# Compressed attention logits: the sink in column 0, and reductions over the visible blocks only

**Trace summary.** How to read it: one execution, slowest core, us unless ns; L and a number is a source line. 1 busy time by engine, 2 the same in 40 slices (tenths; PEclk the granted TensorE clock), 3 DMA queues, 4 the chain that set the end, 5 groups by cost and what they waited for, 6 DMA issues and landing times.

```text
span 909.2 us, 16177 instructions
## 1 busy us (share of the span) xinstructions
PE 873.1 (96%) x4974; PEld 742.7 (82%) x4974; DVE 638.1 (70%) x1215; ACT 557.1 (61%) x1561; POOL 556.1 (61%) x772
## 2 busy tenths in 40 slices
PE   7999998999999999999999999999898999999995
PEld 7769776888888888888888888888786888888884
DVE  2664766898999989999999999998665432342313
ACT  2353456788888888788778788886546224224221
POOL 0352007899999999999989999996243222222222
PEclk9999999999999999999999999999999999999998
DMA  9997392132232251422322313401540020100101
GB/s 286 391 368 254 113 293 101 27 119 80 79 114 62 79 168 70 157 79 57 130 68 79 130 46 113 140 25 70 209 173 1 3 91 1 72 21 1 47 1 48
DMA packets 62650, 99.23 MB, mean 109 GB/s; under 512 B 15728, under 2 KB 43888, under 8 KB 59120
## 3 DMA queue, kind: packets, MB, share of 16 engines
q1 hardware_dynamic: 49168, 68.45, 23.1%
q10 hardware_dynamic: 13408, 29.81, 9.0%
HBM read 80.55 MB, written 26.35 MB: 118 GB/s over the span
## 4 chain that ended last, share of the span: by engine, by line
PE 74%; DVE 10%; ACT 6%; issue 5%; POOL 3%; DMA 1%; ACTq 1%; SPq 0%; DVEq 0%; POOLq 0%
PE banks L1050 32%; PE banks L1761 16%; PE banks L1723 8%; PE banks L817 4%; PE banks L1102 3%; PE banks L743 2%; PE banks L1077 2%; PE banks L797 2%; DVE pp L1327 1%; PE banks L733 1%; PE banks L1111 1%; DVE ws L1375 1%; DVE qn L1355 1%; DMA arena<-in_L_attn_h 1%; ACT prob L1241 1%
## 5 line engine op out<-in xcount | busy, mean ns | idle before, releaser
L1050 PE MATMUL banks<-fold,aoT 128*128 128x512 f32 x768 | 204.1, 401 | 0.1
L1904 POOL TENSOR_TENSOR gus<-arena,gus 128x512 fp32r<-128x512 f32 x43 | 65.0, 1512 | 172.3 <-ACT gus L1808 172.3
L1050 PEld LDWEIGHTS banks<-fold,aoT 128*128 128x128 f32 x768 | 136.0, 190 | 23.2 <-issue 0.5
L1871 DVE SCALAR_TENSOR_TENSOR arena<-banks,sg,arena 128x512 f32<-128x512 f32 x44 | 33.0, 751 | 128.8 <-ACT arena L1803 128.8
L1803 ACT ACTIVATE arena<-banks,sg 128x512 f32<-128x512 f32 x44 | 30.4, 691 | 121.9 <-PE banks L1761 121.8
L1459 POOL TENSOR_TENSOR both<-pp,kons 64x512 fp32r<-64x512 f32 x64 | 104.4, 1632 | 0.0
L1050 PE MATMUL banks<-k_st,qT 128*128 128x200 f32 (+7 forms) x768 | 103.4, 284 | 0.0
L1050 PEld LDWEIGHTS banks<-k_st,qT 128*128 128x128 f32 x768 | 92.8, 193 | 0.5 <-DVE qT L1346 0.5
L1723 PE MATMUL banks<-w_hi,gus 128*128 128x512 f32 x352 | 87.2, 390 | 1.9 <-DVE gus L1876 1.1
L1761 PE MATMUL banks<-hT_even,w_hi 128*128 128x512 f32 x338 | 82.0, 393 | 2.8 <-ACT hfull L1787 2.8
L1761 PE MATMUL banks<-hT_odd,w_hi 128*128 128x512 f32 x352 | 83.9, 390 | 0.0
(11 more groups left out here) (204 smaller groups left out, 1959.4 us busy)
## 6 DMA issues: line engine op xcount, KB each, us to landing
arena<-in_wq_blocks ACTq DMA_DIRECT2D x8, 1056.0 KB, 4.7
wq_words<-in_wq_blocks ACTq DMA_DIRECT2D x8, 1056.0 KB, 7.0
w_lo<-wq_words SPq DMA_DIRECT2D x11, 768.0 KB, 8.3
go_raw<-in_w_go SPq DMA_DIRECT2D x16, 512.0 KB, 5.2
k_st<-k_parts SPq DMA_DIRECT2D x32, 192.0 KB, 2.8
comp_raw<-in_w_comp SPq DMA_DIRECT2D x4, 1024.0 KB, 18.9
v_st<-v_parts SPq DMA_DIRECT2D x32, 128.0 KB, 2.5
x_t<-in_L_attn_h SPq DMA_DIRECT2D x32, 128.0 KB, 2.6
```

The costliest lines, as they stand in the source:

```text
L1050: last = pe.matmul(out, lhs[a], rhs[b], start=start and q == 0 and u == 0, stop=stop and q == n - 1 and u == 2)
L1871: dve.scalar_tensor_tensor(gu[:, n % 2], GU[2 * (n % 2) + 1][:], sg[:, 1, h:h + 1], gu[:, n % 2], ALU.mult, ALU.mult).then_inc(gued.sem, 1)
L1904: pool.tensor_tensor(gus[:, n % 2, 1], gu[:, n % 2], gus[:, n % 2, 0].bitcast(F32), ALU.subtract).then_inc(gu_lo.sem, 1)
```

**Timings so far.**

| | before |
|---|---|
| time, median of three runs | 912.0 us |
| the profiled execution's own time | 910.97 us |
| its span | 909.2 us |
| TensorE busy | 873.1 us (96%), 4974 matmuls |
| VectorE busy | 638.1 us (70%), 1215 instructions |
| ScalarE busy | 557.1 us (61%) |
| GpSimd busy | 556.1 us (61%) |
| chain that ended last: share on TensorE | 74% |
| the same: on VectorE | 10% |
| the same: on ScalarE | 6% |

**Computes.**

```python
nb = t // M                                            # 64 blocks
ck = rmsnorm(h.reshape(b, nb, M * HID) @ W_comp, k_norm_w)
valid = blk_end[None, :] < pos[:, None]
c_scores = jnp.einsum('bhtd,bnd->bhtn', q, ck) * scale
c_out = attend(c_scores, valid[None, None], sink, ck, 'bhtn,bnd->bhtd')
...
def attend(scores, mask, sink, v, sub):
    logits = jnp.where(mask, scores, jnp.float32(-1e+30))
    sink_col = jnp.broadcast_to(sink[None, :, None, None], (b, h, t, 1))
    probs = softmax(concatenate([logits, sink_col], axis=-1), axis=-1)[..., :-1]
    return jnp.einsum(sub, probs, v)
...
ao = c_out + sw_out                                    # then two projections
```

**Patch.** The sink's column of `logits` (and so of `cs`, the shifted copy that is exponentiated) moves from the end, column 64, to the front, column 0; the blocks stand in columns 1 to 64. With that the visible columns of a tile lie side by side: the sink and the first `g.blocks` blocks. VectorE's maximum and its sum read only these. The subtraction and the exponential still work on all 65 columns.

```diff
 def compressed_logits(g):
-    dve.scalar_tensor_tensor(logits[:, g.j, :, 0:g.blocks], S_COMP[:, :, 0:g.blocks], LENGTH * SCALE, mask,
+    dve.scalar_tensor_tensor(logits[:, g.j, :, 1:g.blocks + 1], S_COMP[:, :, 0:g.blocks], LENGTH * SCALE, mask,
                              ALU.mult, ALU.add).then_inc(s["c_log"], 1)
 def compressed_max(g):
-    dve.tensor_reduce(cmx[:, g.slot], logits[:, g.j], AX.X, ALU.max).then_inc(s["c_max"], 1)
+    dve.tensor_reduce(cmx[:, g.slot], logits[:, g.j, :, 0:g.blocks + 1], AX.X, ALU.max).then_inc(s["c_max"], 1)
 def compressed_sum(g):
-    dve.tensor_reduce(csm[:, g.slot], cs[:, g.slot], AX.X, ALU.add).then_inc(s["c_sum"], 1)
+    dve.tensor_reduce(csm[:, g.slot], cs[:, g.slot, :, 0:g.blocks + 1], AX.X, ALU.add).then_inc(s["c_sum"], 1)
 # before the steps
-for sums, sinks, at in ((logits, sinkb, NB), (prob, sink_e, P)):
+for sums, sinks, at in ((logits, sinkb, 0), (prob, sink_e, P)):
 def hide_blocks(g):
-        pool.memset(logits[:, g.j, :, PER:NB], NEVER).then_inc(s["c_wide"], 1)
+        pool.memset(logits[:, g.j, :, PER + 1:NB + 1], NEVER).then_inc(s["c_wide"], 1)
 def compressed_over_sum(g):
-    pool.tensor_tensor(pc[:, g.slot].rearrange("p (h n) -> p h n", h=HG), cs[:, g.slot, :, 0:NB],
+    pool.tensor_tensor(pc[:, g.slot].rearrange("p (h n) -> p h n", h=HG), cs[:, g.slot, :, 1:NB + 1],
                        crs[:, g.slot].unsqueeze(2).broadcast_to([P, HG, NB]), ALU.mult
 # GpSimd, before the steps
-pool.memset(logits[:, :, :, 0:NB], NEVER).then_inc(s["c_wide"], 1)
+pool.memset(logits[:, :, :, 1:NB + 1], NEVER).then_inc(s["c_wide"], 1)
```

**Forecast.** The prediction took TensorE to bound most of the attention, VectorE only where a batch begins. Of about 15 us less VectorE work, only about 3.5 us of TensorE's 7.8 us of waits would return: 908.5 us, range 903.5 to 913.

**After the run.** Run time went down by 0.78%.

The kernel takes 903.86 us (median of 6 runs, 901.82 to 905.1) against 910.59 us of the kernel before on the same chip (6 runs, 908.37 to 913.0): a ratio of 0.9922, with a 95% interval of 0.9903 to 0.9941. It is faster by about 6.7 us. The two profiled executions lie further apart, 909.2 and 900.2 us of span; TensorE's granted clock was 0.96 from 160 to 200 us in the one before and 1.00 in the one after, so sizes are taken from the timed runs and from single stretches.

The account below looks back on a forecast made before the run.

Parts of the forecast that it names:

- In most of the attention TensorE sets the pace: Attention, 200 to 240 us: TensorE busy 39.99 of 40 us, VectorE 35.84; the two change places only where a batch begins.
- The waits are 7.8 us in all, nothing more can be gained through them, somewhat less than half comes back: TensorE's waits for the query scaling, in 13 groups, mostly early in a batch: 7.8 us bounds the gain, about 3.5 expected.
- the chance of 0.61 for no change: Whole kernel: time within 0.5% of before, chance 0.61; faster by over 0.5% had 0.32, slower by over 0.5% 0.07.
- A shorter maximum brings TensorE's next step forward; the sum helps through the step that follows: VectorE's maximum precedes the query scaling that frees the query's bank; the sum comes after it. No separate sizes given.
- The sizes of the reductions: VectorE's maximum and sum: each saves 0.23 us in a batch's first tile, nothing in the eighth, 0.12 us on average.
- VectorE's instructions come at other moments beside GpSimd's: Strongest way to slower: 0.1 us in each of 64 groups where VectorE sets the pace, 6.4 us, time about 918 us.

**Why the prediction was wrong.**

**What made the kernel faster.** The shorter sum, and it alone: with the sum alone on the visible columns the kernel took 902.79 us (ratio 0.992, 0.9904 to 0.9936), with the maximum alone 909.78 (0.9995, 0.9986 to 1.0005). GpSimd cannot divide by the sum before its reciprocal comes; behind the division stands the rotation of the query, and where VectorE's 64x512 masking, with two SBUF inputs, starts behind that rotation (50 of 64 groups before), it ends 0.54 or 0.55 us after the rotation's end. So an earlier sum lets that masking end sooner (1010 to 936 ns on average), and with it come the merge, ScalarE's exponential, the window sum, the query scaling and TensorE's next query product, all sooner. Two runs carry this. With the sum short, but 8.1 us of idle reductions given to VectorE behind the reciprocal, the kernel still took 903.56 us (against 908.77 before; ratio 0.9945), so most of the gain is not VectorE's load. With the sum at full length, but the masking fed from a matmul bank and its masking left out, the kernel took 893.47 us (ratio 0.9838), with the instruction at 673 ns: GpSimd's lateness enters VectorE there. The effect can also turn round: with both reductions cut to 9 columns in every tile, the rotation came ahead of the masking in eight groups where it had come behind, and these steps took 0.13 to 0.26 us longer than in the changed kernel, though the kernel as a whole took 900.32 us.

**"In most of the attention TensorE sets the pace": wrong, and the dearest step.** It rested on 39.99 busy us of 40. But from 200 to 240 us steps still became shorter, and in the sixth tile of the first batch the mean step, from one query scaling to the next, fell from 7.65 to 7.56 us. The record of the values product ahead of the query product is 0.87 us long, while the query product can start 0.71 us after it (the shortest seen in the traces); so a wait of up to 0.16 us in a step looks busy. The Trainium skill says that matmul busy time is not a good measure of how close a kernel is to its limit (Perfetto Trace Analysis, "Identifying the Most-Contended Engine"); this case agrees: the windows show 39.99 and 40.00 busy us from 200 to 240 us, before and after, while the kernel became faster.

**"The waits are 7.8 us in all, nothing more can be gained through them, somewhat less than half comes back": the bound was wrong.** This is the step that gave the number. Over the whole attention the recorded waits of TensorE for the query scaling fell only from 9.6 to 8.3 us, while the time fell by 6.7. Measured from matmul to matmul, over 60 steps, the waits at this place were 17.1 us before and 12.9 after (12.9 with the sum alone shortened, 17.2 with the maximum alone, 6.2 with the masking fed from a matmul bank); so most of the fall is in waits that the matmul records cover. The term was about half of what came, 3.5 against 6.7 us, and the chance of 0.61 for no change rested on it. That 903.86 us still lies inside the range of 903.5 to 913 us is luck, since the way there was another.

**"A shorter maximum brings TensorE's next step forward; the sum helps through the step that follows": the roles were the wrong way round.** The maximum stands ahead of the query scaling in VectorE's order, but so does the window sum, which needs ScalarE's exponential; maximum and exponential ended at 433.67 and 433.68 us in the step that was read, and with the maximum alone shortened, VectorE's idle time before the window sum grew from 2.7 to 8.3 us. In that step it is 2.80 us from the end of the masking to the query scaling before and after the change. The sum, said to help only through the step that follows, brought all of the gain, through GpSimd. My first theory after the result, that both reductions lie on one loop of VectorE and GpSimd, fell on the same measurement.

**The sizes of the reductions were right.** 0.23 us less at 36 elements was expected; 424 fell to 191 and 192 ns, and at 132 elements 291 ns were left.

**"VectorE's instructions come at other moments beside GpSimd's", as the way to slower: the right place with the wrong sign.** The 1010 ns of the masking were not its own length: about a third of them was waiting behind GpSimd (it takes 680 to 690 ns in most of the ten groups where it starts first), and the change made that less. The comparison was in the trace before: VectorE's subtractions of twice as many rows (128x512) with one operand in a matmul bank take 663 to 688 ns.

**What stays open.** Feeding the masking from a matmul bank removed both directions of the collision, VectorE behind GpSimd's rotation and GpSimd's own masking (1630 to 1292 ns) behind VectorE's; how its gain splits was not measured. Of the 6.7 us, 4.2 were found ahead of the query product; the rest was not traced. That giving VectorE's work back kept 5.2 us and not all of the gain may be noise or a small part that is load.

**What to carry to other kernels.**

Before a shorter instruction is counted, look at what its successor on the engine also waits for, and at who on another engine starts on its result: here the instruction ahead of the critical one was worth nothing, and the one behind it everything. Read TensorE's slack from start to start of the same two products over several steps, not from busy time or recorded waits. An instruction far longer than a larger one of its kind on the same engine is probably waiting inside its record; see which GpSimd instruction ends just before it does, and which of the two started first: moving one of them can turn their order, and then it costs time. And before a sum of waits in a stretch is compared between two kernels, see that the edges of the stretch fall on the same work in both.

**What was not expected of the hardware.**

A 64x512 float32 multiplication of two SBUF tensors on VectorE took 1010 ns on average beside GpSimd's work, 680 to 690 ns in most groups where it started ahead of GpSimd's rotation, and a subtraction of the same size with one operand in a matmul bank took 673 ns. The rotation took about 740 ns, and 1060 to 1280 behind the multiplication; GpSimd's own 64x512 multiplication went from 1630 to 1292 ns when VectorE's was changed so. The time that such an instruction is held is shown as its busy time, on both engines, and in no wait.
